# Second layer: ScalarE makes the two copies of the adapter product's high part, VectorE the low part later; the store of tile 61 moves behind the last turns

## What was changed

ScalarE gets a function `stack_high`, which makes both copies of the high part of `ht`; VectorE's `stack_h` keeps the masking only, and its subtraction moves into `stack_low`, which the program calls later: for tile a behind `finish(a - 2)`, for tile b behind an operand sum and a low part. VectorE now waits for the stack of the tile before (`ht_done`) ahead of the masking. In the last pair the store of tile 61 (`TILES - 3`) is issued behind the three last turns.

```diff
@@ -802,7 +802,6 @@
                     load_x1(b)
                     store_out(a - 2)
                     turn_tile(a)
-                    store_out(b - 2)
 
                 for t in range(PLAIN):
                     plain_tile(t)
@@ -812,6 +811,7 @@
                 for n, ks in enumerate(LAST_PARTS):
                     sp.wait_ge(rq_done, TILES + n)
                     turn_rq(rqt_last, ks).then_inc(rqt_last_in[n], 16)
+                store_out(TILES - 3)
                 store_out(TILES - 2)
                 for h in range(2):
                     half = slice(h * HALF, (h + 1) * HALF)
@@ -1066,6 +1066,16 @@
                         last = act.activation(to[:, j], a_raw[:, b, j, :].rearrange("p (k r) -> p k r", r=RANK), ACT.Copy)
                     last.then_inc(slot_done, 1)
 
+                def stack_high(t):
+
+                    act.wait_ge(masked_done, t + 1)
+                    if 1 <= t <= PLAIN:
+                        act.wait_ge(r_ps[1], t)
+                    elif t > PLAIN:
+                        act.wait_ge(lora_ps, 2 * (t - PLAIN))
+                    act.activation(ht[0:LR, :], h_masked[:, :], ACT.Copy).then_inc(h_hi_done, 1)
+                    act.activation(ht[2 * LR:3 * LR, :], h_masked[:, :], ACT.Copy).then_inc(ht_done, 1)
+
                 def left(t):
 
                     m = t - PLAIN
@@ -1101,6 +1111,7 @@
                     high(n + 4)
                     seed_22(p)
                     high(n + 5)
+                    stack_high(a)
                     snap(a)
                     high(n + 6)
                     high(n + 7)
@@ -1110,18 +1121,22 @@
                     if b + QUAD < TILES:
                         fill_slot(a + QUAD)
                         fill_slot(b + QUAD)
+                    stack_high(b)
                     if p < PAIRS - 1:
                         high(n + 9)
                         left(b)
                         high(n + 10)
 
+                stack_high(0)
                 value(0, 0)
                 turned_hi(1)
                 value(0, 1)
                 for t in range(1, PLAIN - 1):
+                    stack_high(t)
                     turned_hi(t + 1)
                     for g in range(2):
                         value(t, g)
+                stack_high(PLAIN - 1)
                 high(0)
                 high(1)
                 for g in range(2):
@@ -1382,17 +1397,14 @@
                     r, n = t % QUAD, t + 1
                     part = slice(r * LR, (r + 1) * LR)
                     dve.wait_ge(h1_ps, t // QUAD + 1)
+                    if t >= 1:
+                        dve.wait_ge(ht_done, 2 * t)
                     dve.tensor_tensor(h_masked[:, :], bank_h[part, :], slot_mask[part, :], ALU.mult)\
                        .then_inc(masked_done, 1)
-                    dve.wait_ge(masked_done, n)
-
-                    if 1 <= t <= PLAIN:
-                        dve.wait_ge(r_ps[1], t)
-                    elif t > PLAIN:
-                        dve.wait_ge(lora_ps, 2 * (t - PLAIN))
-                    dve.tensor_copy(ht[0:LR, :], h_masked[:, :]).then_inc(h_hi_done, 1)
-                    dve.tensor_copy(ht[2 * LR:3 * LR, :], h_masked[:, :]).then_inc(ht_done, 1)
-                    dve.wait_ge(h_hi_done, n)
+
+                def stack_low(t):
+
+                    dve.wait_ge(h_hi_done, t + 1)
                     dve.tensor_tensor(ht[LR:2 * LR, :], h_masked[:, :], ht[0:LR, :].bitcast(F32), ALU.subtract)\
                        .then_inc(ht_done, 1)
 
@@ -1448,6 +1460,7 @@
                     if t >= 1:
                         quantize_tile(t - 1)
                     stack_h(t)
+                    stack_low(t)
                     if t >= 2:
                         finish(t - 2, banks_f)
                     if t < PLAIN - 1:
@@ -1467,6 +1480,7 @@
                     operand_sum(n + 5)
                     low(n + 5)
                     finish(a - 2, banks_f)
+                    stack_low(a)
                     low(n + 6)
                     low(n + 7)
                     operand_sum(n + 8)
@@ -1476,6 +1490,7 @@
                         stack_h(b)
                         operand_sum(n + 9)
                         low(n + 8)
+                        stack_low(b)
                         finish(b - 2, banks_f)
 
                 dve.wait_ge(ones_set, 1)
@@ -1491,6 +1506,7 @@
                     pair(p)
 
                 stack_h(TILES - 1)
+                stack_low(TILES - 1)
                 quantize_tile(TILES - 2)
                 mix(TILES - 1)
                 for n, ks in enumerate(LAST_PARTS):
```

## The program it belongs to

```python
# layer 0: a 64x64 matrix per batch entry, then a dense layer with a top-2 mix of 8 rank-16 experts
y = einsum('bct,bcd->bdt', x, weights[itok_B_0_15])
x = x + (y @ W_base.T + b_base + 2.0 * top2_experts(y))

# layer 1: a dense layer with a rank-16 adapter per batch entry, then a layer on FP8 operands
r = einsum('bsd,od->bso', x, base_weight) + base_bias
h = einsum('bsd,brd->bsr', x, lora_A_w[itok_B_6_15])
r = r + einsum('bsr,bor->bso', h, lora_B_w[itok_B_6_15])
q = (r / input_scale).astype(float8_e4m3fn)
w = (weight / weight_scale).astype(float8_e4m3fn)
x = x + (q.astype(float32) @ w.astype(float32)) * (input_scale * weight_scale) + bias
```

## Where the time went without the edit

| what | before |
|---|---|
| median of 3 runs | 1942.28 us (1937.94 to 1947.41) |
| profiled execution, its own time | 1934.35 us |
| its span in the trace | 1932.6 us |
| PE (TensorE matmul) busy | 1895.6 us, 98% |
| DVE (VectorE) busy | 1531.4 us, 79% |
| ACT (ScalarE) busy | 451.0 us, 23% |
| POOL (GpSimd) busy | 486.4 us, 25% |
| chain that ended last | PE 83%, DVE 10%, issue 3% |

### One profiled run, no edit

One profiled execution on the slowest core, in us unless ns is written; L12 is line 12 of the kernel. 1 busy time (PEld: TensorE's weight loads), 2 busy tenths in 40 slices (PEclk: granted clock), 3 DMA queues, 4 the chain that ended last, 5 costly groups with the idle time before them and its releaser, 6 DMA issues.

```text
span 1932.6 us, 35254 instructions
## 1 busy us (share of the span) xinstructions
PE 1895.6 (98%) x12180; PEld 1594.5 (83%) x12180; DVE 1531.4 (79%) x3564; ACT 451.0 (23%) x1081; POOL 486.4 (25%) x318
## 2 busy tenths in 40 slices
PE   9999999999999999999999999999999999999997
PEld 7999998999999999999977777677667677677674
DVE  7676667687778777786665789888988988988987
ACT  4111111112211212111111122322323223222221
POOL 2335555451110111101122211221221221211221
PEclk9999999999999999999999999999999999999999
DMA  7555554543334333343266664555455555455453
GB/s 230 176 186 172 165 182 149 158 136 111 108 111 129 118 111 108 116 129 105 83 219 206 191 206 151 165 176 156 161 177 149 163 176 176 143 170 165 154 153 112
DMA packets 215790, 297.34 MB, mean 154 GB/s; under 512 B 98534, under 2 KB 154856, under 8 KB 214892
## 3 DMA queue, kind: packets, MB, share of 16 engines
q1 hardware_dynamic: 215084, 295.06, 48.5%
q10 hardware_dynamic: 576, 0.80, 0.1%
HBM read 165.73 MB, written 113.25 MB: 144 GB/s over the span
## 4 chain that ended last, share of the span: by engine, by line
PE 83%; DVE 10%; issue 3%; SPq 1%; ACT 1%; DMA 1%; DVEq 0%; ACTq 0%
PE bank_g L1545 13%; PE bank_g L1546 13%; PE bank_g L1547 13%; PE bank_y L1653 8%; PE bank_g L1713 7%; PE bank_g L1717 7%; PE bank_g L1715 7%; PE bank_y L1526 3%; PE bank_y L1637 2%; DVE rq L1354 2%; PE bank_g L1576 1%; PE bank_g L1577 1%; PE bank_g L1575 1%; DVE val L1350 1%; PE bank_g L1685 1%
## 5 line engine op out<-in xcount | busy, mean ns | idle before, releaser
L1545 PE MATMUL bank_g<-w0h,st_h 128*128 128x384 f32 (+1 forms) x1536 | 521.5, 340 | 4.8 <-DVE ring L1285 2.6
L1546 PE MATMUL bank_g<-w0l,st_h 128*128 128x384 f32 (+1 forms) x1536 | 516.1, 336 | 0.0
L1547 PE MATMUL bank_g<-w0h,st_l 128*128 128x384 f32 (+1 forms) x1536 | 515.5, 336 | 0.0
L942 POOL TENSOR_TENSOR obuf<-obuf,bias_sb 128x512 f32<-128x512 f32 x124 | 187.9, 1535 | 668.7 <-DMA obuf<-x_scratch 668.7
L1545 PEld LDWEIGHTS bank_g<-w0h,st_h 128*128 128x128 f32 x1536 | 288.2, 188 | 20.8 <-issue 18.9
L1546 PEld LDWEIGHTS bank_g<-w0l,st_h 128*128 128x128 f32 x1536 | 288.4, 188 | 0.0
L1547 PEld LDWEIGHTS bank_g<-w0h,st_l 128*128 128x128 f32 x1536 | 288.2, 188 | 0.0
L833 POOL TENSOR_TENSOR ring<-ring,b_base_sb 128x1024 f32<-128x1024 f32 x63 | 151.2, 2412 | 494.9 <-PE bank_y L1526 457.4
L1653 PE MATMUL bank_y<-wq,rqt 128*128 128x512 bf16 x992 | 227.9, 383 | 2.9 <-DMA rqt<-rq 2.9
L1653 PEld LDWEIGHTS bank_y<-wq,rqt 128*128 128x128 bf16 x992 | 92.7, 99 | 123.5 <-issue 19.2
L1713 PE MATMUL bank_g<-w1h,st_h 128*128 128x512 f32 (+1 forms) x452 | 182.7, 404 | 0.0
(11 more groups left out here) (135 smaller groups left out, 2881.2 us busy)
## 6 DMA issues: line engine op xcount, KB each, us to landing
ring<-x SPq DMA_DIRECT2D x64, 512.0 KB, 4.3
x_scratch<-ring SPq DMA_DIRECT2D x64, 512.0 KB, 2.6
x1t_scratch<-x_blocks SPq DMA_DIRECT2D x256, 128.0 KB, 2.4
ring<-x1t_scratch SPq DMA_DIRECT2D x62, 512.0 KB, 5.6
obuf<-x_scratch SPq DMA_DIRECT2D x62, 512.0 KB, 3.7
out<-obuf SPq DMA_DIRECT2D x62, 512.0 KB, 4.4
b_stack<-b_split SPq DMA_DIRECT2D x384, 64.0 KB, 2.3
raw<-w1t SPq DMA_DIRECT2D x32, 256.0 KB, 3.3
```

Of the source, the lines that this page charges most:

```text
L942: last = pool.tensor_tensor(part, part, bias2_sb[:, half], ALU.add)
L1545: pe.matmul(to, st_h[:, rows], w0h[:, cols], start=(k == 0), stop=False)
L1546: pe.matmul(to, st_h[:, rows], w0l[:, cols], start=False, stop=False)
L1547: last = pe.matmul(to, st_l[:, rows], w0h[:, cols], start=False, stop=(k == KC - 1))
```

## Measured

Run time went up by 1.2%.

| what | before | after |
|---|---|---|
| median | 1943.63 us (4 runs, 1937.94 to 1947.41) | 1969.82 us (4 runs, 1955.26 to 1973.25) |
| ratio of the times | | 1.0125, 95% interval 1.0075 to 1.0175 |
| profiled execution, its own time | 1934.35 us | 1955.26 us |
| its span in the trace | 1932.6 us | 1953.3 us |
| its mean granted TensorE clock | 0.995 | 0.998 |

The change made the kernel slower by 1.25%. The two traces differ by 20.7 us, and it is this difference that is taken apart here. Four other executions of the changed kernel spanned 1965.5 to 1971.5 us, at a mean granted clock of 0.990 to 0.992 where the traced one had 0.998. So the clock may account for what lies between 20.7 us and the some 24 us of the ratio; this was not taken apart, and the clocks of the other executions of the kernel before are not known.

A forecast was written before the change was run, and what follows sets the result against it. The prediction took TensorE to set the second layer's pace, with VectorE making its operands. It summed +4 us of waits in the pairs and -4 us at the end to about nothing: 1942 us, range 1934 to 1950.

The forecast's parts named there:

- What bounds the place: Second layer: TensorE sets the pace; its 13.1 us wait, 20 times, is the only one inside pairs the change can touch.
- The stack comes 0.5 us later on average: Odd tile of each pair: stack ready about 0.5 us later; TensorE waits 0 to 8 us more over 27 pairs, likeliest 4.
- the forecast's own sum: Odd tile on VectorE: low part behind two operations, some 0.7 us each, against two casts removed, about 0.9 us for both.
- In pairs where GpSimd stretched the casts: Odd tile, second layer: where GpSimd's disturbance lengthened the casts, the stack's ready time was to be nearly unchanged.
- Tile a has slack: Second layer: the even tile's stack was said to have slack; no size was given.
- the copies for tile 63 stand behind ScalarE's snapshot: Kernel end: copies queue behind the snapshot (1904.10 to 1904.79), so VectorE's last quantizations start about 1.3 us later.
- The last turns no longer wait for the store of tile 61: Kernel end: each turn goes when its part is ready, products end near 1925 instead of 1928.9; 4 us gained, 2 to 6.
- the stores crowd the last microseconds: Kernel end: about 1.5 MB of stores were to crowd the last microseconds.
- The strongest way to slower: Every pair pays 0.5 to 1 us, +20 us, 4 back at the end, 1958 us; slower by over 0.5%: chance 0.07.

## Afterwards

### Why the prediction was wrong

The prediction was 1942 us (1934 to 1950), within 0.5% of before; measured was a ratio of 1.0125, and a median of 1969.82 us. The main cause of the loss: for the second tile of each pair (b), VectorE makes the low part of `ht`, the stack of the adapter product, behind an operand sum and an operand's low part, so that TensorE, which needs the stack, waits longer in every pair. Its wait on the stack in the pairs rose from 13.1 to 39.4 us. With that low part alone moved up again in the changed kernel, right behind the masking, the kernel took 0.85% less than before; with that low part alone moved down in the old kernel, it took 2.70% more.

- *What bounds the place: TensorE's wait for the stack of the odd tile (b).* Right; ahead of the last pair it is the only wait of TensorE that the change moved by more than 0.2 us. The pairs from the second to the last took 26.4 us more, where the whole trace took 20.7 us more.
- *The stack comes 0.5 us later on average, and TensorE waits 0 to 8 us more over 27 pairs, likeliest 4.* This is the step that failed, in both of its halves. The 0.5 us takes the two casts off VectorE at the time that they took when stretched (made longer while GpSimd worked), about 0.9 us. Undisturbed they take 0.43 us, and with that the forecast's own sum gives 1.0 us. The stretch did not go away with them: over all of VectorE's operations between the adapter matmul of the first tile (a) and that of b, the time above each operation's shortest was 2.19 us a pair before and 2.17 after. The way between these two matmuls grew by 1.00 us a pair. From the masking to the low part's end it grew by 0.74 us on average (1.58 to 2.32 us), and by 0.83 us where nothing was stretched (1.09 to 1.92 us). The step from half a microsecond a pair to 4 us in all has no ground: TensorE already waited for the stack in 20 of the 27 pairs, also in 11 of the 15 whose casts were not stretched, and in those each delay is paid in full. Even the forecast 0.5 us makes 10 us over 20 pairs, and 13.5 us over 27. The slack in the others was worth 0.14 us a pair.
- *In pairs where GpSimd stretched the casts, the stack comes nearly as early as before.* Right from the masking on, wrong for TensorE. In the 11 such pairs of 26 the stack took 2.25 us from the masking's start before and 2.38 after. But ahead of the masking, a's mix and quantization took 7.21 us before and 7.82 after, and from a's matmul to b's it took 10.14 and 11.00 us. In the other 15 pairs that was 10.06 and 11.15 us. Over all pairs the operand sum that took the casts' place was stretched as well: its mean rose from 0.680 to 0.966 us. Taking a stretched operation away does not take the stretch away when another of VectorE's operations moves into the same moment.
- *Tile a has slack.* Right: in the changed kernel a's stack was complete 5.47 us before TensorE's matmul for it on average. With its copies and low part back on VectorE, at once behind its masking, the wait of TensorE was still 38.0 us.
- *At the end the copies for tile 63 stand behind ScalarE's snapshot, and VectorE's last quantizations start about 1.3 us later.* Right: the first copy ran from 1931.55, behind the snapshot that began at 1930.96. The last quantizing operation started 18.2 us behind the last pair's first adapter matmul, where it had been 17.1, so 1.1 us later.
- *The last turns no longer wait for the store of tile 61; 4 us gained at the end, 2 to 6.* The mechanism was right, the size a little low: 6.1 us, from 31.9 to 25.8 us between the last pair's first adapter matmul and the end. The forecast had the stores crowd the last microseconds; in fact from the last product to the end it took 3.9 us, and 3.7 before. The store moved alone in the old kernel gave the same 25.8 us, and a time 0.31% below before.
- *The strongest way to slower: every pair pays the 0.5 to 1 us, 20 us in all with 4 back at the end, 1958 us.* That is what happened. Every pair paid, 1.00 us on average, with 6.1 us back at the end. It should have been the forecast and not the rival, since TensorE already waited in 20 of 27 pairs.

The copies on ScalarE are not to blame. With them there and b's low part right behind the masking, the stack took 1.10 us in place of 1.58, and the pairs from the second to the last took 745.4 us; in the old kernel they took 749.9 us.

### What to carry to other kernels

Where one engine waits for a small operation of another in most rounds, the time by which that operation comes later is paid in full in the rounds that already wait, even if the move takes work off the second engine as a whole: count these rounds, and multiply. Price an operation that is taken away at its undisturbed time; the stretch that another engine lays on it can pass to the next operation (VectorE's was 2.19 us a pair before and 2.17 after). Work handed to an idle engine paid here only where what depends on it still came as soon as it could. And a store queued in front of the last transfers that something waits for cost the end 6.1 us, though its own issue took 0.34 us: the queue stood until the store's data were ready.

### What the runs showed of the hardware

A stretch on VectorE follows the moment and not the operation. Before, the casts of 32x128 took 0.21 us at best and 1.33 us at most, and each of the 20 stretched ones of layer 1 overlapped with GpSimd's work in time. After, ScalarE's copies of the same tile ran 0.29 to 0.31 us in all 64 tiles. Groups of VectorE (xcount | busy us, mean ns | idle before): the operand sum behind the masking has a mean of 680 ns before and of 966 ns after, when it stands in the casts' place. With b's low part moved back right behind the masking, the sum has 680 ns again, and now the low part is stretched, 379 ns for the 281 of the last line.

```profile
L1436 DVE TENSOR_TENSOR bank_t<-s_even,ring 128x512 f32<-128x512 f32 x26 | 17.7, 680 | 0.0
```

```profile
L1448 DVE TENSOR_TENSOR bank_t<-s_even,ring 128x512 f32<-128x512 f32 x26 | 25.1, 966 | 0.8
...
L1408 DVE TENSOR_TENSOR ht<-h_masked,ht 32x128 fp32r<-32x128 f32 x52 | 14.6, 281 | 1.6
```

GpSimd (POOL) in one pair after; an operand sum of 1.35 us ran from 1456.84 on, while GpSimd was at this work:

```profile
1454.46 3.17 POOL L942 TENSOR_TENSOR obuf<-obuf,bias_sb 128x512 f32<-128x512 f32 x2 [3.93 <-DMA obuf<-x_scratch]
```

The Trainium skill, SBUF — State Buffer, section "SBUF: two separate sides", says that VectorE and GpSimd share a pair of ports which one of them holds as a lock for a whole instruction. VectorE takes it for an operation in a two-port mode and, against a GpSimd operation that reads SBUF, for one with two inputs in SBUF; ScalarE's ports never wait on anyone. The trace agrees: this sum has two such inputs, and this GpSimd operation reads SBUF. ScalarE's copies were never stretched. The operand sum with one input in PSUM (`s_even` from `ring` and `bank_t`) took 0.67 to 0.69 us each time, before and after.

Handing a tile over cost 0.04 and 0.03 us here. With b's low part right behind the masking, the masking ended in one pair at 1440.32, ScalarE's copy ran from 1440.36 to 1440.67, and VectorE's low part started at 1440.70.

```profile
1440.36 0.31 ACT L1076 ACTIVATE ht<-h_masked 32x128 fp32r<-32x128 f32 x1 [4.16 <-DVE h_masked L1402]
```

The end gained a faster clock as well. TensorE before, by stretch (us, busy us and instructions, granted clock, DMA share, GB/s): it had nothing to do for 6.9 us, and then did the last sixteen products in 5.80 us at a granted clock of 0.61, so mostly at the lower level, 1.2 GHz.

```profile
1912.50:1916.20 3.70, 3.61 (x16) 1.00 0.00 0
1916.20:1923.10 6.90, 0.00 (x0) 0.83 0.35 105
1923.10:1928.90 5.80, 5.80 (x16) 0.61 0.29 105
```

And after: the pauses between the last products were 0.38 and 1.01 us, the clock stayed at 1.00, and the same sixteen products took 2.86 + 1.04 = 3.90 us, 1.9 us less.

```profile
1940.50:1944.20 3.70, 3.61 (x16) 1.00 0.17 35
1944.50:1947.40 2.90, 2.86 (x12) 1.00 0.15 31
1948.30:1949.50 1.20, 1.04 (x4) 1.00 1.00 403
```
